# The turned embeddings stored feature by feature instead of sample by sample

### What is the reference?

```python
e = jnp.stack([tbl_0[ids[:, 0]], ..., tbl_26[ids[:, 26]]], axis=1)   # 512 x 27 x 128, f32
dot = jnp.einsum('bnd,bmd->bnm', e, e)                               # 512 x 27 x 27
z = dot.reshape(512, 27 * 27)[:, idx]                                # the 351 pairs i < j
h = jnp.concatenate([z, dense_ctx], axis=1)                          # 512 x 367
h = jnp.maximum(h @ W_top1 + b_top1, 0.0)                            # 512 wide
h = jnp.maximum(h @ W_top2 + b_top2, 0.0)                            # 256 wide
y = h @ W_top3                                                       # 512 x 1
```

### What was edited?

`emb_t` is stored as feature, then sample, instead of sample, then feature. The copies from PSUM now write runs of 128 to 512 elements in place of single elements or runs of up to four at steps of 27 elements; the gram's operand, 27 elements side by side before, has one element every 512.

```diff
-        emb_t = sb("emb_t", [P, B, NF])
+        emb_t = sb("emb_t", [P, NF, B])
...
         def emb_t_copy(eng_copy, c, i):
 
-            src = ps_emb[:, (c * NB + i) % 2, :].rearrange("p (f b) -> p b f", b=P)
+            src = ps_emb[:, (c * NB + i) % 2, :].rearrange("p (f b) -> p f b", b=P)
             for at, f, n in runs(batches[c][i]):
-                last = eng_copy(emb_t[:, c * P:(c + 1) * P, f:f + n], src[:, :, at:at + n])
+                last = eng_copy(emb_t[:, f:f + n, c * P:(c + 1) * P], src[:, at:at + n, :])
             return last
...
                 for s in range(Q):
                     for k in range(NQ):
-                        e = emb_t[:, c * P + k * Q + s, :]
+                        e = emb_t[:, :, c * P + k * Q + s]
                         out = ps_gram[k * Q:k * Q + NF, s // spb, s % spb * NF:(s % spb + 1) * NF]
                         last = pe.matmul(out, e, e, start=True, stop=True, tile_position=(0, k * Q))
...
-                copy(emb_t[:, b0:B, one_hot[n]], ps_acc[:, n % 2, b0:B]).then_inc(acc_read, 1)
+                copy(emb_t[:, one_hot[n], b0:B], ps_acc[:, n % 2, b0:B]).then_inc(acc_read, 1)
```

### Where does the old version spend its time?

One profiled execution on the slowest core, in us unless ns is written; L12 is line 12 of the kernel. 1 busy time (PEld: TensorE's weight loads), 2 busy tenths in 40 slices (PEclk: granted clock), 3 DMA queues, 4 the chain that ended last, 5 costly groups with the idle time before them and its releaser, 6 DMA issues.

```text
span 116.1 us, 3489 instructions
## 1 busy us (share of the span) xinstructions
PE 96.3 (83%) x1498; PEld 79.3 (68%) x1498; DVE 55.3 (48%) x120; ACT 54.2 (47%) x113; POOL 74.4 (64%) x74
## 2 busy tenths in 40 slices
PE   6959999959999499709999495699998399839993
PEld 6647687656867387408797375699887378839891
DVE  5389998979397892972000080090210174106200
ACT  4286396792977848742074050025470054302253
POOL 5678777777777777787777777777777773000000
PEclk9995899999999999996799958679999999995999
DMA  4899757746636973532212221211211211000000
GB/s 61 255 247 234 192 137 219 213 93 193 188 79 185 123 232 106 141 87 64 68 45 51 68 51 51 69 49 45 72 47 51 68 51 45 6 6 0 6 0 1
DMA packets 7319, 11.31 MB, mean 97 GB/s; under 512 B 3817, under 2 KB 4457, under 8 KB 7304
## 3 DMA queue, kind: packets, MB, share of 16 engines
q1 hardware_dynamic: 4952, 6.49, 21.1%
q0 software_dynamic: 2208, 4.53, 15.7%
q10 hardware_dynamic: 144, 0.07, 0.2%
HBM read 11.08 MB, written 0.00 MB: 95 GB/s over the span
## 4 chain that ended last, share of the span: by engine, by line
PE 75%; issue 14%; DMA 3%; DVE 3%; ACT 2%; SPq 1%
PE ps_acc L376 34%; PE ps_gram L406 12%; PE ps_emb L389 8%; PE ps_acc L433 8%; PE ps_acc L447 6%; DMA table<-in_tbl 3%; PE ps_z L419 2%; PE ps_emb L433 1%; PE ps_acc L458 1%; PE ps_gram L433 1%; PE ps_bc L360 1%; PE ps_z L360 1%; SPq L289 1%; DVE z L511 1%; ACT emb_t L542 1%
## 5 line engine op out<-in xcount | busy, mean ns | idle before, releaser
L315 POOL DMA_INDIRECT emb<-in_tbl,ids_sb x69 | 72.8, 1056 | 22.0 <-issue 20.4
L376 PE MATMUL ps_acc<-hot,hi 125*128 125x512 f32 (+1 forms) x80 | 33.6, 420 | 1.4 <-DVE hot L495 1.4
L376 PE MATMUL ps_acc<-hot,lo 125*128 125x512 f32 (+1 forms) x80 | 32.7, 409 | 0.0
L495 DVE TENSOR_SCALAR hot<-id_row,cst 125x1024 fp32r<-125x1024 f32 (+2 forms) x44 | 27.6, 690 | 7.6 <-ACT id_row L556 7.6
L406 PE MATMUL ps_gram<-emb_t 128*27 128x27 f32 x1024 | 13.5, 198 | 8.5 <-issue 7.6
L376 PEld LDWEIGHTS ps_acc<-hot,hi 125*128 125x128 f32 x80 | 16.2, 202 | 4.5 <-DVE lo L479 1.5
L406 PEld LDWEIGHTS ps_gram<-emb_t 128*27 128x27 f32 x1024 | 11.4, 109 | 11.1 <-issue 10.4
L542 ACT ACTIVATE emb_t<-ps_acc 128x512 f32<-128x512 f32 (+1 forms) x10 | 11.8, 1179 | 15.3 <-PE ps_acc L376 15.3
L376 PEld LDWEIGHTS ps_acc<-hot,lo 125*128 125x128 f32 x80 | 16.2, 203 | 3.0
L389 PE MATMUL ps_emb<-cst,emb 128*128 128x128 f32 x69 | 11.8, 300 | 6.7 <-issue 6.7
L511 DVE STREAM_TRANSPOSE z<-ps_gram 128x832 f32<-128x832 f32 (+2 forms) x5 | 4.4, 873 | 25.5 <-PE ps_gram L406 25.5
(11 more groups left out here) (39 smaller groups left out, 58.6 us busy)
## 6 DMA issues: line engine op xcount, KB each, us to landing
table<-in_tbl SPq DMA_DIRECT2D x9, 448.0 KB
emb<-in_tbl,ids_sb POOLq DMA_INDIRECT x69, 3.3
w<-in_W_top SPq DMA_DIRECT2D x1, 512.0 KB
table<-in_tbl SPq DMA_DIRECT2D x9, 52.0 KB
table<-in_tbl SPq DMA_DIRECT2D x2, 224.0 KB
cst<-in_consts ACTq DMA_DIRECT2D x1, 68.0 KB, 2.0
w<-in_W_top SPq DMA_DIRECT2D x3, 22.0 KB
w<-in_W_top SPq DMA_DIRECT2D x2, 32.0 KB
```

The costliest lines, as they stand in the source:

```text
L315: pool.indirect_dma_start(emb[:, c % ER, i * (BANK // P) + s, :], None, tables[f], bass.IndirectOffsetOnAxis(ap=index, axis=0)).then_inc(r ...
L376: last = pe.matmul(ps_acc[:, n % 2, b0:B], part[0:VP, n % PR, q, :], hot[0:VP, n % 2, q, b0:B], start=(q == 0 and part is hi), stop=(q == ...
L495: dve.tensor_scalar(hot[0:VP, n % 2, q0:q1, b0:B], id_row[0:VP, n % IR, k0:k1, b0:B], row_no[0:VP, q0 - k0:q0 - k0 + 1], None, ALU.is_equa ...
```

### How fast was the old version?

| what | value |
|---|---|
| time, median of 3 runs | 116.44 us |
| span of the profiled execution | 116.1 us |
| PE (TensorE matmul) busy | 96.3 us, 83% of the span |
| PEld (TensorE weight load) busy | 79.3 us, 68% |
| POOL (GpSimd) busy | 74.4 us, 64% |
| DVE (VectorE) busy | 55.3 us, 48% |
| ACT (ScalarE) busy | 54.2 us, 47% |
| mean granted TensorE clock | 0.926 |

### Did it help?

Slower: a run takes 4.7% more time than it did.

| | kernel before | changed kernel |
|---|---|---|
| time, median | 116.66 us (115.36 to 117.6, 4 runs) | 122.4 us (120.9 to 123.3, 4 runs) |
| ratio to before | | 1.047, 95% interval 1.030 to 1.063 |
| span of the profiled execution | 116.1 us | 121.4 us (its time was 123.25 us) |
| PE busy | 96.3 us | 107.0 us |
| ACT busy | 54.2 us | 57.0 us |

A run's time lies about 1.9 us above the span of its records, as the changed kernel's two numbers show, so the profiled execution of before took about 118 us and not its span of 116.1. Both profiles are thus of slower executions; by the runs within 1.5% of each kernel's fastest the medians are 116.44 and 121.2 us.

What follows compares the result with a forecast made beforehand. The prediction took TensorE's four grams to bound the end: 11.6 us of dearer strided reads, partly hidden by 7.3 us of issue gaps, some 5 to 11 us net, against 0.3 us gained on copies; forecast 122 us, range 115.3 to 138.

Steps and rivals of the forecast that it cites:

- 122 us, slower: Whole kernel: predicted time 122 us, range 115.3 to 138; chance of slower 0.60, within 2% 0.32, faster by over 2% 0.08.
- Copies that write runs are twice as cheap, and mostly off the path: ScalarE's 512-wide copies: 1204 ns against 622 ns, about 0.58 us won ten times, but only 0.3 us counted as gain.
- The strided read takes the overlap of the column groups away, 24.3 ns a record: Gram matmuls on TensorE: 24.3 ns instead of 13.0 for each of 1,024 records if overlap goes, 11.6 us more.
- The issue gaps inside the grams, 7.3 us, hide part of it: 5 to 11 us net: Inside the four grams: issue gaps, 7.3 us together, absorb part of the 11.6 us, leaving some 5 to 11 us net.
- TensorE alone sets the end from 61 us on: From 61 us on, the chain of waits runs through TensorE's four grams with hardly another engine in it.

Runs made afterwards that it cites:

- the copies alone: Changed kernel with its copies as changed, but the gram reads 27 elements side by side from emb_t's features 15 to 18: 116.05 us, 0.989 of before.

### Why the forecast had the number and missed the road to it

**Main cause.** The changed kernel took 122.4 us in place of 116.66 for the most part because its gathers came late. The gram's operand stepped exactly 2,048 bytes from element to element. While TensorE read so, the other engines' work in SBUF slowed down, GpSimd's gathers among it (up to 2.69 us in place of 0.94), and the last gather was issued at 100.38 us in place of 95.98. TensorE stood idle for 4.90 us for those rows, ahead of the last gram. Three runs show it: with 16 bytes of padding a feature, a step of 2,064 bytes, as the only change the time was 115.55 us, 0.984 of before; the changed kernel without the last chunk's gathers ran at 117.15 us, 1.011 of before; and the kernel before with its gathers delayed by 4.6 us of fills on GpSimd rose by 3.8 us to 120.12 us. Taking the same gathers out of the kernel before brought it down too, from 117.23 to 114.06 us, but from its first gram to its last matmul by 0.9 us only, against 6.1 us in the changed kernel.

**The two traces add up.** Until TensorE's last matmul the changed kernel took 5.36 us more:

| stretch | before, us | changed, us | difference |
|---|---|---|---|
| issue of the last gather | 95.98 | 100.38 | +4.40 |
| from it to the last turn of rows | 2.69 | 2.84 | +0.15 |
| on to the last gram | 1.03 | 1.63 | +0.60 |
| last gram, until the next layer starts | 4.49 | 6.34 | +1.85 |
| on to the end | 10.02 | 8.38 | -1.64 |

The last row is TensorE's clock for the most part. The second layer behind the last gram was granted half clock before (1.2 of 2.4 GHz for nearly all of it) and took 3.60 us; in the changed kernel it had full clock and took 2.05 us. The windows of the trace show the granted clock behind the count in brackets; before:

```profile
104.20:107.60 3.40, 3.40 (x23) 0.53 0.02 5
```

and changed:

```profile
111.20:113.10 1.90, 1.90 (x19) 1.00 0.00 0
```

Ahead of it TensorE had stood for 2.03 us inside the last gram in the kernel before; the changed one read for 6.41 us without a gap. The +0.60 us ahead of the last gram is clock as well: after its wait of 2.98 us the changed kernel was granted 0.62 from 101.8 to 104.9 us, where the kernel before had 1.00 from 98.2 to 99.7.

**Point by point.**
- *122 us, slower.* Measured 122.4 us. That the size came out is luck: the forecast had it all as longer grams, and it came from late gathers for the most part.
- *Copies that write runs are twice as cheap, and mostly off the path.* Right: 1204 ns became 598 ns. With the copies alone the time was 0.989 of before (0.980 to 0.998), 1.2 us by the medians where 0.3 was counted, but within the spread of the kernel before (114.76 to 119.65 us); from the first gram to the last matmul it was 52.9 us against 52.8.
- *The strided read takes the overlap of the column groups away, 24.3 ns a record.* The size was right, 25.1 ns. The cause was not: a far step as such is not what did it, since a step of 2,064 bytes costs 16.4 ns. Whether the overlap is what goes at 2,048 bytes, no run shows. The Trainium skill, "SBUF — State Buffer", section "Door 1: The DMA port swizzle", says that an access which crosses to a new 16-byte line pays a penalty. Both steps cross at every element, and 16.4 ns against 13.0 agrees with it. The further price, from 16.4 to 25.1 ns, hangs here on the step of 2,048 bytes.
- *The issue gaps inside the grams, 7.3 us, hide part of it: 5 to 11 us net.* The gaps vanished wholly, and the four grams took 25.7 us instead of 21.6: 4.1 us net, a little under the forecast, whose own terms, 11.6 less 7.3, give 4.3 us when the gaps go wholly.
- *TensorE alone sets the end from 61 us on.* This is the step that failed. The chain named hardly another engine, but the turns wait for gathered rows and the trace puts such a wait down to issue, the name for idle time without a recorded cause: the 0.26 us gap ahead of a turn was the one sign from there on that the gathers had no slack, and earlier in that chain a gap of 3.50 us stood ahead of a turn. TensorE was not even late: in both traces it came to the turns of the last chunk at 94 to 95 us, having lost 2.2 us on the first three grams and won it back, in an earlier first gram (60.37 against 61.45 us) and in the work around the second gram, which took 1.6 us less at full clock (1.00 against 0.58 ahead of that gram and 0.73 behind it). Of the grams' 4.1 us only the last gram's 1.85 lay behind the gathers, and the stretch behind it gave 1.64 back. In its place the runs showed the issue of the last gathers setting the end: it came 4.40 us late, and TensorE idled for 4.90 us.
- *What the forecast did not have at all:* that a read of TensorE would slow the other engines.

**What stays open.** Whether a gather is held up in reading its indices or in writing what it hands to the DMA was not tried, nor which of the two reads, weights or moving data, does the harm. Only the steps of 2,048 and 2,064 bytes were run, and why the one harms and the other does not, no run shows. Without late gathers the strided grams cost 3.1 us by the medians (117.15 against 114.06) and 1.3 us from the first gram to the last matmul in one trace of each, so the grams' own price is known only roughly. Ahead of the first gram, where the two kernels without the last gathers differ in their copies alone, the traces of all runs spread from 57.7 to 61.4 us; what makes that spread is not known.

### What carries over to other kernels?

When a layout gives TensorE's operand a step of 2,048 bytes, a few elements of padding are worth trying first: here 16 bytes a feature took the whole loss of 4.7% away. Other powers of two were not run. Look beyond the engine that reads: put the timelines of the other engines beside the stretch and ask which of them has no slack. An idle time put down to issue, ahead of an instruction that waits for a DMA, is to be checked against the time at which that DMA was issued.

### What did the runs show of the hardware that was not expected?

At a step of 2,048 bytes TensorE's reads slowed ScalarE, VectorE and GpSimd at once. A copy of 128 x 384 on ScalarE took 3.19 us beside the first gram, where the padded layout had 0.49 us; a VectorE copy of 128 x 512 took 2.69 us beside the second, against 0.68 us just after it and 0.68 us beside that gram in the padded layout. Copies that do not touch PSUM were slowed as well: eight of VectorE from SBUF to SBUF, `zc` from `z`, took 4.66 us beside the second gram, where the padded layout had 0.73 us. VectorE stood idle during the first gram, so that the gather of 2.13 us at 62.87 us was not held up by VectorE. In the changed kernel's timelines, ScalarE:

```profile
60.30 3.19 ACT L542 ACTIVATE emb_t<-ps_acc 128x384 f32<-128x384 f32 x1 [2.04 <-PE ps_acc L376]
62.75 2.95 ACT L542 ACTIVATE emb_t<-ps_emb 128x128 f32<-128x128 f32 x1
```

and VectorE, whose idle time in brackets covers the first gram:

```profile
66.69 1.05 DVE L511 STREAM_TRANSPOSE z<-ps_gram 128x832 f32<-128x832 f32 x1 [14.58 <-PE ps_gram L406]
67.77 4.66 DVE L329 COPY zc<-z 128x9 f32<-128x9 f32 x8
71.63 2.69 DVE L323 COPY emb_t<-ps_emb 128x512 f32<-128x512 f32 x1
...
77.30 0.68 DVE L323 COPY emb_t<-ps_emb 128x512 f32<-128x512 f32 x1
```

The Trainium skill, "SBUF — State Buffer", section "Who interferes with whom", says that TensorE and ScalarE never wait on anyone. The measurement differs and decides: 3.19 us against 0.49 us for the same copy on ScalarE, with the 16 bytes of padding as the only change in the program.
